# Graph layer with layer norm: each signal of TensorE carried by a drain behind a group of products

### Which function is being tuned?

```python
theta = x[dst] - x[src]
w = jax.nn.sigmoid(jax.nn.relu(theta @ W1 + b1) @ W2 + b2)
w_theta = w * theta
agg = jax.ops.segment_sum(w_theta, dst, num_segments=n_nodes)
indeg = jax.ops.segment_sum(jnp.ones((dst.shape[0], 1), x.dtype), dst, num_segments=n_nodes)
return agg + indeg * (x @ W4 + b4)
...
x = _layernorm(x + _L0_gnn_ref(...), axis=-1)
```

### Which lines change?

The last matmul or transpose of each group no longer counts the semaphore up. A drain instruction on TensorE stands behind the group and counts it up instead. `carry`, which has no signal, is as it was.

```diff
@@ project_group @@
-                last = nc.tensor.matmul(ps_hid[0:z.tp, t * F:(t + 1) * F], group_cols[:, s, t, :],
+                nc.tensor.matmul(ps_hid[0:z.tp, t * F:(t + 1) * F], group_cols[:, s, t, :],
                                         w14[:, 0:F], start=True, stop=True)
-            last.then_inc(turned, 1)
+            nc.tensor.drain().then_inc(turned, 1)
@@ turn_half @@
-                last = nc.tensor.transpose(ps_hid[:, (t - n[0]) * P:(t - n[0] + 1) * P],
+                nc.tensor.transpose(ps_hid[:, (t - n[0]) * P:(t - n[0] + 1) * P],
                                            gath[:, slot_of(g) + t, F:2 * F], ident[:, :])
-            last.then_inc(turned, 1)
+            nc.tensor.drain().then_inc(turned, 1)
@@ own_side @@
-                    last = nc.tensor.matmul(ps_z[b][:, t, :], hot_ne[0:WK, b, t * P:(t + 1) * P],
+                    nc.tensor.matmul(ps_z[b][:, t, :], hot_ne[0:WK, b, t * P:(t + 1) * P],
...
-                        last = nc.tensor.matmul(ps_z[b][:, t, :], minus_xT[:, b, t, :], w14[:, 0:F],
+                        nc.tensor.matmul(ps_z[b][:, t, :], minus_xT[:, b, t, :], w14[:, 0:F],
                                                 start=False, stop=True)
-                last.then_inc(z_ready, 1)
+                nc.tensor.drain().then_inc(z_ready, 1)
@@ add_up @@
-                    last = nc.tensor.matmul(ps_sum[:, 0:SW], hot_en[:, b, t, :], scaled_x[:, b, t, :],
+                    nc.tensor.matmul(ps_sum[:, 0:SW], hot_en[:, b, t, :], scaled_x[:, b, t, :],
                                             start=(g == 0 and t == 0), stop=(stop and t == tiles_of(g) - 1))
-                last.then_inc(summed, 1)
+                nc.tensor.drain().then_inc(summed, 1)
@@ project_window @@
-                nc.tensor.matmul(ps_win[:, 0:2 * F], winT[:, c % 2, :], w14[:, :], start=True, stop=True)\
-                    .then_inc(win_ready, 1)
+                nc.tensor.matmul(ps_win[:, 0:2 * F], winT[:, c % 2, :], w14[:, :], start=True, stop=True)
+                nc.tensor.drain().then_inc(win_ready, 1)
```

### Where does the old version spend its time?

One profiled execution on the slowest core, in us unless ns is written; L12 is line 12 of the kernel. 1 busy time (PEld: TensorE's weight loads), 2 busy tenths in 40 slices (PEclk: granted clock), 3 DMA queues, 4 the chain that ended last, 5 costly groups with the idle time before them and its releaser, 6 DMA issues.

```text
span 5668.3 us, 43194 instructions
## 1 busy us (share of the span) xinstructions
PE 1971.7 (35%) x10963; PEld 1812.0 (32%) x10963; DVE 2903.4 (51%) x4875; ACT 1228.3 (22%) x2163; POOL 3057.4 (54%) x3229
## 2 busy tenths in 40 slices
PE   3445333333333333333333333333333333333333
PEld 3344332333233233323323333333323323332333
DVE  2234555555455455545545555555555545554555
ACT  1222221222122222212212222222222212221222
POOL 4334555555555555555555555555555555555554
PEclk8667666656666565566656666655665666666665
DMA  4343444444444444444444344344444444443443
GB/s 142 109 111 112 124 126 124 126 125 124 126 125 128 125 125 125 125 127 122 128 125 124 122 124 128 122 126 128 125 121 124 127 122 125 125 125 117 120 129 88
DMA packets 320392, 698.18 MB, mean 123 GB/s; under 512 B 126510, under 2 KB 202496, under 8 KB 305397
## 3 DMA queue, kind: packets, MB, share of 16 engines
q0 software_dynamic: 151344, 408.89, 25.4%
q1 hardware_dynamic: 151920, 262.96, 13.9%
q10 hardware_dynamic: 16879, 23.55, 1.5%
HBM read 663.32 MB, written 31.81 MB: 123 GB/s over the span
## 4 chain that ended last, share of the span: by engine, by line
DVE 41%; another core or an unknown queue 40%; issue 9%; PE 6%; ACTq 2%; ACT 1%; DVEq 1%; SPq 1%; DMA 0%; POOL 0%; POOLq 0%
DVE scaled_x L691 8%; DVE diff L670 8%; DVE ps_z L661 6%; DVE logit L678 6%; DVE hot_en L683 4%; PE ps_sum L544 3%; ACTq L375 2%; PE ps_z L527 2%; DVE square L648 1%; DVE rstd L650 1%; DVE y L727 1%; DVE mix L725 1%; DVE stats L730 1%; DVE own L702 1%
## 5 line engine op out<-in xcount | busy, mean ns | idle before, releaser
L511 POOL DMA_INDIRECT arena<-table,src_at x3013 | 2855.5, 948 | 2254.3 <-DVE scaled_x L691 1371.1
L544 PE MATMUL ps_sum<-scaled_x,hot_en 128*128 128x130 f32 x6446 | 1364.8, 394 | 2451.2 <-DVE scaled_x L691 1909.4
L544 PEld LDWEIGHTS ps_sum<-scaled_x,hot_en 128*128 128x128 f32 x6446 | 1278.0, 301 | 2513.2 <-issue 2512.2
L661 DVE TENSOR_TENSOR ps_z<-ps_z,arena 128x896 f32<-128x896 f32 x431 | 476.6, 1106 | 1744.5 <-remote 1701.6
L601 ACT ACTIVATE ps_log<-logit,b_col 128x7 f32<-128x7 f32 x461 | 124.1, 269 | 3975.0 <-DVE logit L678 3448.1
L691 DVE TENSOR_TENSOR scaled_x<-arena,ps_log 128x896 f32<-128x896 f32 x461 | 496.0, 1076 | 184.4 <-ACT ps_log L601 184.4
L670 DVE SCALAR_TENSOR_TENSOR diff<-ps_z,w_rows 128x896 f32<-128x896 f32 x461 | 502.5, 1090 | 103.6 <-PE ps_z L527 61.9
L678 DVE TENSOR_REDUCE logit<-diff 128x7 f32<-128x896 f32 x461 | 497.8, 1080 | 24.7 <-issue 0.5
L586 ACT ACTIVATE away<-dst_rows,neg_ids 126x896 bf16<-126x896 int32 x461 | 474.3, 1029 | 120.4 <-issue 120.4
L683 DVE TENSOR_TENSOR hot_en<-ps_win,rel 128x896 f32<-128x896 f32 x461 | 497.3, 1079 | 0.0
L522 PE MATMUL ps_z<-parts,hot_ne 126*128 126x128 bf16 x3223 | 403.6, 272 | 252.1 <-ACT hot_ne L594 152.0
(11 more groups left out here) (76 smaller groups left out, 862.2 us busy)
## 6 DMA issues: line engine op xcount, KB each, us to landing
dst_rows<-in_dst SPq DMA_DIRECT2D x115, 1764.0 KB
arena<-table,src_at POOLq DMA_INDIRECT x3013
parts<-parts_of SPq DMA_DIRECT2D x461, 31.5 KB
table<-group_rows ACTq DMA_DIRECT2D x25, 500.0 KB
parts_of<-stage SPq DMA_DIRECT2D x116, 96.0 KB
winT<-in_x_cols SPq DMA_DIRECT2D x116, 64.0 KB
window<-in_x SPq DMA_DIRECT2D x116, 64.0 KB
out<-yout SPq DMA_DIRECT2D x116, 64.0 KB
```

The source lines that it names most:

```text
L511: nc.gpsimd.indirect_dma_start(gath[:, slot_of(g) + t, :], None, table, ids)\
L544: last = nc.tensor.matmul(ps_sum[:, 0:SW], hot_en[:, b, t, :], scaled_x[:, b, t, :], start=(g == 0 and t == 0), stop=(stop and t == tiles_ ...
L661: v.tensor_tensor(ps_z[b][:, 0:n, :], ps_z[b][:, 0:n, :], gath[:, lo:lo + n, 0:F], ALU.subtract).then_inc(z_read, 1)
```

### How fast was the old version?

| | us |
|---|---|
| median of 3 runs | 5643.49 (5635.01 to 5652.2) |
| profiled execution | 5670.04, span 5668.3 |
| PE busy | 1971.7 (35%), 10963 instructions |
| PE weight loads | 1812.0 (32%) |
| VectorE busy | 2903.4 (51%) |
| ScalarE busy | 1228.3 (22%) |
| GpSimd busy | 3057.4 (54%) |
| mean DMA rate | 123 GB/s |

### What was predicted before the run?

It took gathers to bound the long stretch. Hops at the carried sums and in the first stage, (50 + 60) x 0.1 = 11 us, partly swallowed by the gathers' waits, became +8 us: 5651 us, range 5630 to 5688 us.

### Did it help?

Slower: a run takes 0.65% more time than it did.

Before took 5639.61 us (median of 16 runs, 5617.03 to 5670.54), after 5672.98 us (16 runs, 5657.13 to 5701.0). The ratio is 1.0065, with a 95% interval of 1.0045 to 1.0084: slower by about 36 us by the ratio, 33 us by the two medians. The likeliest case of the prediction, no change, did not come about; the time lies in the range.

A forecast was written before the change was run, and what follows sets the result against it.

The forecast's parts named there:

- The likeliest case of the prediction, no change: Whole kernel: time within 0.3% of before, given a chance of 0.69.
- The kernel is held by its gathers; the products are long done, so most signals arrive where nobody waits: Long stretch behind the first thirty batches: 1701.6 of VectorE's 1744.5 us idle ended with a transfer, so later signals mostly cost nothing.
- Fifty hops (signals that VectorE waits for) at the carried sums cost 0.1 us each, +5 us: Where carried sums are taken: VectorE waits for the last scatter product, about 170 us on the chain, 50 hops at 0.1 us.
- In the first stage sixty hops that count, at 0.1 us, +6 us: First 30 batches, VectorE waiting for ps_z: up to 90 hops, a third hidden, 60 at 0.1 us each.
- The strongest case, a whole product of 0.394 us on 140 hops, 55 us: All 140 hops: each drain costs a whole product and gathers issue later, giving 5698 us; slower by over 0.3% had chance 0.24.
- 117 windows: Groups of window products on TensorE, each given a drain behind it; about 117 such drains were counted.

### Why was the prediction half right?

The change cost 36 us by the ratio (1.0065, interval 1.0045 to 1.0084) and 33 us by the medians (5640 to 5673 us). The prediction had put it at +8 us, most likely within 0.3%, in a range that holds the measured time.

**Main cause.** The loss is in the first 30 batches, where TensorE's groups stand one behind the other in the chain of each batch and the next batch waits for the last of them. With drains in these batches alone the kernel lost 0.84% (48 us); with drains in all the others alone it gained 0.47% (27 us). The start of the 31st batch's scaling says the same: 557.2 and 575.2 us in two traces without drains in the first stage, 607.2, 611.4 and 616.1 us in three with them, a difference of means of 45 us, or 1.5 us a batch. Of the net 36 us, about 31 hang on the drains carrying the signals: the same drains without signals left the time as it was (1.0000, interval 0.9988 to 1.0012), while the change on the same chip was at 1.0056.

**What makes these 45 us.** Averaged over the batches of each trace that can be followed whole, from the start of a batch's ps_z to the end of its projection TensorE took 7.95 and 8.19 us without the drains, and 10.3 to 10.4 us with them: +2.3 us. Of that 0.9 us is there before the sums begin (5.1 to 6.0 us), two drains at 0.44 us, since the next group's weights no longer load beside the last product. 0.6 us is in the sums themselves: their mean length rose from 1.94 to 2.54 us, as 12 of 24 groups took over 3 us (3.37 us is the group at 1.2 GHz, 1.73 us at 2.4 GHz), where before none of 27 did and 21 took under 2.2 us. The rest is the drain behind the sums (0.7 us) and a slower projection (0.16 us). About 0.8 us of the 2.3 us are taken up by ScalarE's wait behind it, which was there before (2.56 and 2.85 us before, 1.9 after). No run changed the clock alone, so its share is read from the traces and not isolated.

**How much of it is TensorE's hold.** With a bare drain behind each group and the signals on the products, TensorE took nearly the same time for the chain of a batch, 10.2 and 9.9 us. The 31st batch came at 594.9 and 581.9 us, +22 us and not +45 us. But these two traces also had the shortest issues of ScalarE (L375, the transfer of a later group's columns, which lies in the chain of each batch): 94.7 and 87.5 us, against 99.3 to 106.0 us with the change's drains and 96.2 and 107.3 us without any. With these issues taken off, the batch starts at 461.0 and 467.9 us without drains, at 507.9, 511.6 and 510.1 us with drains that carry the signals, and at 500.2 and 494.4 us with bare ones: +45 us and +33 us. So TensorE's hold makes about 33 of the 45 us.

**What isn't explained.** About 12 us of the first stage come only with the signals on the drains. In the whole kernel that difference was 31 us, so some 19 us of it must lie elsewhere or in the differences between executions. The trace has these signals only 0.02 us later each, 3 us over the some 150 places of the first stage. How they come to 31 us stays open.

**Step by step.**

- "The kernel is held by its gathers; the products are long done, so most signals arrive where nobody waits": the outcome came, the reason is wrong, and that was luck. VectorE's idle time ahead of the subtraction was 1744.5 us before and 1752.3 us after. But by the recorded counts 1657 of 1706 us of its long waits there ended with TensorE's signal of ps_z, and none with a gather; that signal came 13.5 us (median) behind the modelled end of its product. After the change the profile itself names the drain for 1677 us. So nearly every one of these signals arrives where VectorE waits. They cost little because each leaves only 0.02 us later. The prediction read "another core or an unknown queue" as a transfer.
- "Fifty hops (signals that VectorE waits for) at the carried sums cost 0.1 us each, +5 us": wrong in sign and in the count. VectorE takes the sums 116 times, and waited 527.3 us for them by the page of before, not 170 us; 464.9 us of it had the name of a transfer, though this wait is for TensorE alone. From 1000 to 5400 us it waited 468.5 us before, and 435.7 us with drains in the long stretch alone. The prediction took the 3.38 us of the scatter group as given and only added to it. But 3.37 us is that group at 1.2 GHz, and with the drains twice as many groups (108 of 408 against 53 of 404) ran at 2.4 GHz in 1.8 us. That goes with the 27 us gained; that the clock is the cause of the gain wasn't isolated.
- "In the first stage sixty hops that count, at 0.1 us, +6 us": this is the term that decided, and it was mis-sized, 6 us against 45 us. It counted where VectorE waits for ps_z (61.9 us) and priced the delay of a signal. Most of the cost lay in TensorE's own order: 0.44 us at a place for the lost overlap, four or five places a batch, and a clock that came back later. An idle list by waiting engine doesn't show that, as TensorE isn't waiting for anyone there.
- "The strongest case, a whole product of 0.394 us on 140 hops, 55 us": near the truth for the first stage, by the size of a place (0.44 us) and by the sum (45 us), though of its hops 50 were in the long stretch, which lost nothing.
- That the time fell into the range at all is the difference of two misses, a first stage that lost 45 to 48 us and a long stretch that gained some 27 us. The prediction's 117 windows are 116; the figure entered no sum.

### What carries over to other kernels?

A drain behind a group costs the overlap with the next group's weight load, here 0.44 us, wherever TensorE's groups follow each other in the chain; in the long stretch, where its next group mostly waits anyway, no such loss was seen. Look for such places by the order of work on TensorE, not by who waits for its signal. Ask of every TensorE time in a sum at which clock level it was taken, since with pauses of 0.2 us between groups many moved from one level to the other, in either direction. When the profile puts a wait down to "remote" or an unknown queue, look up what the instruction waits for in the code before you call it a transfer: here it was TensorE's own signal, which came long after the modelled end of its product. And don't read one trace for 20 us: two traces of the same first stage differed by 18 us, 11 us of it in how long ScalarE took to issue one kind of transfer.

### What was unexpected of the hardware?

The drains moved the clock both ways. In the first stage half of the scatter groups (12 of 24) came to run wholly or mostly at 1.2 GHz, where none of 27 had; in the long stretch the number at 2.4 GHz doubled (53 of 404 to 108 of 408 with drains there alone). The granted clock of the two stretches, before, from 59 to 530 us and from 1000 to 5400 us (columns: length, busy of each engine, granted clock, DMA share, GB/s):

```profile
59.00:530.00 471.00, 234.58 (x1383) 212.04 (x1381) 142.57 (x246) 112.15 (x205) 177.32 (x188) 0.70 0.39 108
1000.00:5400.00 4400.00, 1479.72 (x8184) 1365.76 (x8184) 2338.94 (x3901) 951.49 (x1671) 2458.39 (x2597) 0.61 0.41 125
```

After the change:

```profile
59.00:530.00 471.00, 238.42 (x1199) 198.10 (x1199) 122.50 (x209) 97.40 (x178) 155.97 (x165) 0.63 0.35 101
1000.00:5400.00 4400.00, 1462.17 (x8205) 1253.51 (x8202) 2347.75 (x3925) 955.93 (x1678) 2469.30 (x2607) 0.62 0.42 125
```

0.70 became 0.63, and 0.61 became 0.62.

The traces also show how late TensorE's signal can come. In the long stretch of before, the sums of a chunk ended at 2992.46 + 3.29 = 2995.75 us by the profile's model, their signal was counted at 3005.38 us, and VectorE, whose copy of the sums waits for nothing else, started at 3005.41 us, 9.7 us behind the modelled end:

```profile
2992.46 3.29 PE L544 MATMUL ps_sum<-scaled_x,hot_en 128*128 128x130 f32 x14 [3.59 <-issue]
...
2995.59 0.56 PE L522 MATMUL ps_z<-parts,hot_ne 126*128 126x128 bf16 x7
...
3001.71 0.95 POOL L511 DMA_INDIRECT arena<-table,src_at  x1 [0.30 <-issue]
...
3005.41 0.29 DVE L697 COPY sums<-ps_sum 128x130 f32<-128x130 f32 x1 [10.59 <-remote]
```

With drains in the long stretch the same place has the drain's name on it, and TensorE's next group is held as well:

```profile
2996.92 3.36 PE L544 MATMUL ps_sum<-scaled_x,hot_en 128*128 128x130 f32 x14 [3.32 <-issue]
...
3006.17 0.94 POOL L511 DMA_INDIRECT arena<-table,src_at  x1 [0.30 <-issue]
...
3009.93 0.29 DVE L697 COPY sums<-ps_sum 128x130 f32<-128x130 f32 x1 [10.64 <-PEq L546]
...
3010.10 0.91 PE L522 MATMUL ps_z<-parts,hot_ne 126*128 126x128 bf16 x7 [9.81 <-issue]
```

In both, the wait ends 3 us behind GpSimd's last gather of a burst (3001.71 + 0.95 and 3006.17 + 0.94). Before, all 44 waits of over 3 us ahead of this copy ended so, 2.7 to 2.8 us (median 2.74) behind such a gather and 9.2 to 10.1 us behind the modelled end; with drains in the long stretch 25 of 46 did, and most others 1.3 to 2.1 us behind one. VectorE's long waits for ps_z end the same way, most often 3.8 us behind the last gather of a burst. The wait was there before the change and is about as long after. That a burst of gathers holds TensorE's completion or its signal back is a guess from these times; nothing was changed to try it. The Trainium skill ("Perfetto Trace Analysis", "Tensor Engine Instruction (MATMUL, LD_WEIGHTS)") says that the end of a product in a trace is an estimate and not an observation, and the 9.7 us agree with it: here such an end is no proof that the product's signal was out.
